# Routing weights that travel with the dispatched rows, and returning rows added by the gathering transfers

**Profiler page.** One profiled execution on the slowest core, in us unless ns is written; L12 is line 12 of the kernel. 1 busy time (PEld: TensorE's weight loads), 2 busy tenths in 40 slices (PEclk: granted clock), 3 DMA queues, 4 the chain that ended last, 5 costly groups with the idle time before them and its releaser, 6 DMA issues.

```text
span 1136.0 us, 19070 instructions
## 1 busy us (share of the span) xinstructions
PE 943.9 (83%) x5804; PEld 574.3 (51%) x5806; DVE 912.9 (80%) x1954; ACT 749.2 (66%) x1495; POOL 472.2 (42%) x506
## 2 busy tenths in 40 slices
PE   4652499999999879886888889999999997777885
PEld 2331388888888765442222255666666663222212
DVE  7799869999999956668999889876666668899933
ACT  5887378888888325310766666566666665887796
POOL 0169800000001401377776533444444434777772
PEclk9866699999999997886899999999999999899989
DMA  8800022112211111461575366677667763333322
GB/s 291 321 23 10 10 65 71 57 56 60 72 54 39 39 30 56 121 128 54 89 156 120 70 164 190 176 196 202 202 200 203 200 194 58 63 67 65 64 58 56
DMA packets 95021, 123.49 MB, mean 109 GB/s; under 512 B 17427, under 2 KB 69611, under 8 KB 94891
## 3 DMA queue, kind: packets, MB, share of 16 engines
q1 hardware_dynamic: 65421, 72.49, 22.3%
q0 software_dynamic: 18432, 44.07, 12.7%
q10 hardware_dynamic: 11070, 5.73, 6.2%
HBM read 79.49 MB, written 43.13 MB: 108 GB/s over the span
## 4 chain that ended last, share of the span: by engine, by line
PE 40%; DVE 22%; POOL 8%; ACT 7%; issue 7%; DMA 4%; SPq 1%; ACTq 0%; POOLq 0%; DVEq 0%
POOL arena L594 8%; DVE arena L1311 8%; PE psum L915 6%; PE psum L1154 6%; PE psum L1105 6%; DVE nmh L1544 5%; ACT arena L655 4%; PE psum L1061 4%; PE psum L1165 4%; DVE arena L1314 3%; PE psum L1086 3%; PE psum L1143 2%; PE psum L980 2%; DMA d_x<-xsT,slots 2%; DMA arena<-in_w 1%
## 5 line engine op out<-in xcount | busy, mean ns | idle before, releaser
L1544 DVE TENSOR_REDUCE nmh<-psum 128x1 f32<-128x512 f32 x512 | 328.9, 685 | 62.1 <-PE psum L1061 48.5
L655 ACT ACTIVATE arena<-arena,ABC 128x256 f32<-128x256 f32 x608 | 254.5, 496 | 50.3 <-PE psum L915 27.7
L915 PE MATMUL psum<-arena 128*128 128x256 f32 x1024 | 232.9, 387 | 15.7 <-DVE arena L1314 9.0
L1311 DVE SCALAR_TENSOR_TENSOR arena<-arena,decay 128x512 f32<-128x512 f32 x302 | 212.0, 741 | 15.9 <-ACT arena L655 15.5
L915 PEld LDWEIGHTS psum<-arena 128*128 128x128 f32 x1024 | 196.7, 194 | 45.3 <-DVE arena L1314 13.4
L583 POOL DMA_INDIRECT d_xs<-xsT,slots x128 | 125.4, 980 | 81.5 <-issue 43.3
L594 POOL DMA_INDIRECT arena<-d_ys,slots x128 | 124.0, 969 | 44.5 <-issue 38.7
L1061 PE MATMUL psum<-arena 51*128 51x512 bf16 x512 | 104.4, 400 | 36.8 <-DVE nmh L1544 34.5
L610 POOL DMA_DIRECT2D d_ys<-xsT x96 | 69.4, 723 | 140.9 <-ACT xsT L778 134.9
L1314 DVE TENSOR_SCALAR arena<-arena 128x512 f32<-128x512 f32 x304 | 114.7, 417 | 0.0
L567 POOL DMA_INDIRECT xnT<-d_y,slots x16 | 17.5, 1096 | 230.1 <-issue 230.1
(11 more groups left out here) (257 smaller groups left out, 1530.7 us busy)
## 6 DMA issues: line engine op xcount, KB each, us to landing
arena<-in_w SPq DMA_DIRECT2D x192, 152.0 KB, 3.3
d_xs<-zeros SPq DMA_DIRECT2D x50, 256.0 KB, 2.4
arena<-d_xs POOLq DMA_DIRECT2D x96, 128.0 KB, 3.6
d_ys<-xsT POOLq DMA_DIRECT2D x96, 128.0 KB, 3.2
corner_p<-d_runs ACTq DMA_DIRECT2D x27, 192.0 KB, 7.1
w_gu<-in_w_gu SPq DMA_DIRECT2D x13, 256.0 KB, 2.7
up<-in_w_gu SPq DMA_DIRECT2D x12, 256.0 KB, 2.7
d_parts<-arena SPq DMA_DIRECT2D x6, 512.0 KB, 2.6
```

The source lines that it names most:

```text
L655: last = sc.activation(of_state(w, c), both_ways(w, h), ACT.Copy, scale=ABC[:, 1, c:c + 1])
L915: last = pe.matmul(bank[5 + v % 2][:, 2 * h * P:2 * (h + 1) * P], diagC[:, c, :], of_state(w, c), start=(c == 0), stop=(c == CH - 1))
L1311: dve.scalar_tensor_tensor(cur, prev, decay[:, 0:1], cur, ALU.mult, ALU.add).then_inc(step, 1)
L1544: dve.tensor_reduce(nmh[:, n % 2, b * QT + q, a:a + 1], bank[(2, 3, 5)[u % 3]].rearrange("p (a n) -> p a n", a=1), X, ALU.max, negate=True ...
```

**Old kernel.**

- time, median of 3 runs: 1128.15 us (1127.5 to 1137.41)
- the profiled execution: its time, its span: 1137.89 us, 1136.0 us
- busy share of the span: PE 83%, DVE 80%, ACT 66%, POOL 42%
- first dispatching transfer (L583), last: 471.4, 639.1 us
- first turn of a pair's rows on TensorE (L1143), last: 652.6, 940.4 us
- first gather (L594): 953.89 us
- row maxima (DVE, L1544) at the same place of two heads, 16 steps apart, before the pairs: 565.52 and 589.29 us: 23.8 us
- one exponential (ACT, L757, 128x1024): 1.11 us
- from issue to landing of a gather: 2.5 us

**Task.**

```python
# second layer: x is 2 x 1024 x 128
xn = layernorm(x)
q, k, v = (split_heads(xn @ W + b) for W, b in ...)        # 16 heads of 8
att = softmax((q @ k.T + bias[relative position]) / (sqrt(128) * temp)) @ v
scores = sigmoid(xn @ gate_w.T)                            # 64 experts
topk_idx = top 8 of (scores + gate_bias), within the 4 best of 8 groups
topk_w = scores[topk_idx]; topk_w = 2.5 * topk_w / (sum(topk_w) + 1e-20)
rw = zeros(T, 64) with topk_w at topk_idx
expert_out = for each e: (silu(xn @ Wg[e].T) * (xn @ Wu[e].T)) @ Wd[e].T   # 128 -> 88 -> 128
routed = sum over e of rw[:, e] * expert_out[e]
shared = the same with one expert of width 176
out = x + att @ Wp + bp + routed + shared
```

**Patch.** A dispatched row is 192 numbers instead of 128: the token's 128 and its 64 routing weights, normalised beforehand (zero where the expert isn't chosen). When a pair's rows come in, two VectorE operations for each pair compare the expert numbers 1 to 64 with the tile's expert and multiply by the row's weights, and a reduction gives one weight for each row. The copy of the products out of PSUM is split in two and scales by it. Rows are loaded as two tiles of 128 rows, not as 128 pairs of neighbouring rows. The separate weight tables, the scalings and the additions after the gathers are gone; the 128 gathers add to the residual in memory (`compute_op=ALU.add`), choice by choice, at most 8 in flight, and the last four additions wait for them. The pairs are laid into 72 steps instead of 80. A semaphore is shared between two former uses (`cleared`).

```diff
-YBUFS = 6
+RETURNS = 8
 SQUARED = 10
 LAG = 28
 BLOCKS = HEADS * QT * 2
 STEPS = BLOCKS + LAG
-PAIRS_FROM, PAIR_STEPS = 100, 80
+PAIRS_FROM, PAIR_STEPS = 100, 72
 PAIRS_TO = PAIRS_FROM + PAIR_STEPS
 XBUFS, WBUFS, CORNERS = 5, 5, 4
 SHARED_AT = -2
 WCOLS = 2 * I1 + DIM
+ROW = DIM + E1
...
+        xnw = carve(TILES * ROW).rearrange("p (t d) -> p t d", t=TILES)
+        xn1, shares = xnw[:, :, 0:DIM], xnw[:, :, DIM:ROW]
+        numbers, of_pair = carve(E1), carve(MT)
+        picked = carve(4 * E1).rearrange("p (b a e) -> p b a e", b=2, a=2)
+        weight = carve(8).rearrange("p (b a) -> p b a", b=4)
...
-        m_x = act_flat[:, 0:XBUFS * 2 * P].rearrange("p (b i d) -> p b i d", b=XBUFS, i=2)
+        m_x = act_flat[:, 0:XBUFS * 2 * ROW].rearrange("p (b a d) -> p b a d", b=XBUFS, a=2)
...
-        d_xs = nc.dram_tensor("d_xs", (SLOTS * P, DIM), F32).ap()
+        d_xs = nc.dram_tensor("d_xs", (SLOTS * P, ROW), F32).ap()
...
-                sp.dma_start(d_xs[bass.ds(z * 4 * P, 4 * P)].rearrange("(p r) d -> p (r d)", p=P), zeros[:, :]).then_inc(xs_zero, 16)
+                sp.dma_start(d_xs[bass.ds(z * 4 * P, 4 * P)].rearrange("(p a r) d -> p a (r d)", p=P, a=2), zeros[:, 0:2 * ROW].unsqueeze(1).broadcast_to([P, 2, 2 * ROW])).then_inc(xs_zero, 16)
...
                     pool.indirect_dma_start(d_xs, bass.IndirectOffsetOnAxis(ap=slots[:, t, k:k + 1], axis=0),
-                                            xn1[:, t, :], None).then_inc(scattered, 16)
+                                            xnw[:, t, :], None).then_inc(scattered, 16)
 
             dispatch(len(rows))
-
-            returns = [(t, k) for t in range(TILES) for k in range(TOPK)]
-
-            def gather():
-                t, k = returns.pop(0)
-                if t >= YBUFS and k == 0:
-                    pool.wait_ge(y_used, t - YBUFS + 1)
-                pool.indirect_dma_start(ybuf[t % YBUFS][k], None, d_ys, bass.IndirectOffsetOnAxis(ap=slots[:, t, k:k + 1], axis=0)).then_inc(y_in[t % YBUFS], 16)
 
             def load_rows(p):
 
                 if p >= XBUFS:
                     pool.wait_ge(mxT_psum, p - XBUFS + 1)
-                pool.dma_start(m_x[:, p % XBUFS, :, :], d_xs[p * PW:(p + 1) * PW].rearrange("(p i) d -> p i d", i=2)).then_inc(mx_in[p % XBUFS], 16)
+                    pool.wait_ge(picked_ready, p - XBUFS + 1)
+                pool.dma_start(m_x[:, p % XBUFS, :, :], d_xs[p * PW:(p + 1) * PW].rearrange("(a p) d -> p a d", a=2)).then_inc(mx_in[p % XBUFS], 16)
...
-            pool.wait_ge(w8_ready, 1)
-            while returns:
-                gather()
+            pool.wait_ge(sdn_added, CHUNKS)
+            for n in range(TILES * TOPK):
+                k, t = divmod(n, TILES)
+                if n >= RETURNS:
+                    pool.wait_ge(y_in[n % RETURNS], 16 * (n // RETURNS))
+                pool.indirect_dma_start(resid[:, t, :], None, d_ys, bass.IndirectOffsetOnAxis(ap=slots[:, t, k:k + 1], axis=0),
+                                        compute_op=ALU.add).then_inc(y_in[n % RETURNS], 16)
...
-                sc.activation(m_xT[p % 2].rearrange("p (n i) -> p i n", i=2), bank[7][:, 0:PW].rearrange("p (i n) -> p i n", i=2), ACT.Copy).then_inc(mxT_ready, 1)
+                sc.activation(m_xT[p % 2], bank[7][:, 0:PW], ACT.Copy).then_inc(mxT_ready, 1)
 
             def gate_tanh(p):
 
@@ -775,28 +765,16 @@
                 sc.wait_ge(my_psum, p + 1)
                 if p >= 4:
                     sc.wait_ge(my_out[p % 4], 16 * (p // 4))
-                sc.activation(m_y[:, p % 4, :, :].rearrange("p a d -> p (a d)"), bank[7][:, PW:2 * PW], ACT.Copy).then_inc(my_ready, 1)
-
-            def scaled():
-
-                sc.wait_ge(w8_ready, 1)
-                for t in range(TILES):
-                    sc.wait_ge(y_in[t % YBUFS], 16 * TOPK * (t // YBUFS + 1))
-                    for k in range(TOPK):
-                        last = sc.activation(ybuf[t % YBUFS][k], ybuf[t % YBUFS][k], ACT.Copy, scale=w8[:, t, k:k + 1])
-                        if k == TOPK - 1:
-                            last.then_inc(y_scaled, 1)
-                        yield
-
-            products, made = scaled(), 0
+                sc.wait_ge(weight_ready, p + 1)
+                for a in range(2):
+                    last = sc.activation(m_y[:, p % 4, a, :], bank[7][:, PW + a * P:PW + (a + 1) * P], ACT.Copy, scale=weight[:, p % 4, a:a + 1])
+                last.then_inc(my_ready, 1)
...
-                last = pe.matmul(bank[1][0:1, (c + 1) * P:(c + 2) * P], exp_of[:, c:c + 1], ident[:, :], start=True, stop=True)
+                last = pe.matmul(bank[1][:, (c + 1) * P:(c + 2) * P], exp_of[:, c:c + 1].broadcast_to([P, P]), ident[:, :], start=True, stop=True)
...
+            link(dve.tensor_tensor_scan(numbers, ones64, ones64, 0.0, ALU.mult, ALU.add))
             dve.wait_ge(mask_ready, TILES // TB)
+            link(dve.tensor_tensor(shares, sc1, M, ALU.mult))
+            link(dve.tensor_reduce(den1[:, :], shares, X, ALU.add))
+            link(dve.tensor_scalar(den1[:, :], den1[:, :], 1e-20, None, ALU.add))
+            link(dve.reciprocal(den1[:, :], den1[:, :]))
+            link(dve.tensor_scalar(den1[:, :], den1[:, :], 2.5 * 0.5, None, ALU.mult))
+            link(dve.tensor_tensor(shares, shares, den1[:, :].unsqueeze(2).broadcast_to([P, TILES, E1]), ALU.mult))
...
+            link(dve.tensor_scalar(of_pair, bank[1][:, P:P + MT], 1.0, None, ALU.add))
             dve.tensor_copy(etab[:, :], bank[1][0:1, P:3 * P]).then_inc(etab_ready, 1)
-
-            def weights():
-
-                yield dve.tensor_tensor(rw, sc1, M, ALU.mult)
-                yield dve.tensor_reduce(den1[:, :], rw, X, ALU.add)
-                yield dve.tensor_scalar(den1[:, :], den1[:, :], 1e-20, None, ALU.add)
-                yield dve.reciprocal(den1[:, :], den1[:, :])
-                yield dve.tensor_scalar(den1[:, :], den1[:, :], 2.5 * 0.5, None, ALU.mult)
-                yield dve.tensor_tensor(rw, rw, den1[:, :].unsqueeze(2).broadcast_to([P, TILES, E1]), ALU.mult)
-                eq, eq_rw = cmp8b[0:2]
-                for t in range(0, TILES, 2):
-                    yield dve.tensor_tensor(eq, key[:, t:t + 2, :].unsqueeze(2).broadcast_to([P, 2, 8, E1]),
-                                            etop[:, t:t + 2, :].unsqueeze(3).broadcast_to([P, 2, 8, E1]), ALU.is_equal)
-                    yield dve.tensor_tensor(eq_rw, eq, rw[:, t:t + 2, :].unsqueeze(2).broadcast_to([P, 2, 8, E1]), ALU.mult)
-                    yield dve.tensor_reduce(w8[:, t:t + 2, :], eq_rw, X, ALU.add)
...
+            def picks(p):
+
+                dve.wait_ge(mx_in[p % XBUFS], 16 * (p // XBUFS + 1))
+                for a in range(2):
+                    last = dve.scalar_tensor_tensor(picked[:, p % 2, a, :], numbers, of_pair[:, 2 * p + a:2 * p + a + 1], m_x[:, p % XBUFS, a, DIM:ROW],
+                                                    ALU.is_equal, ALU.mult)
+                last.then_inc(picked_ready, 1)
+
+            def weights(p):
+
+                dve.wait_ge(picked_ready, p + 1)
+                if p >= 4:
+                    dve.wait_ge(my_ready, p - 3)
+                dve.tensor_reduce(weight[:, p % 4, :], picked[:, p % 2, :, :], X, ALU.add).then_inc(weight_ready, 1)
+
             def hidden_pair(p):
 
                 dve.wait_ge(mth_ready, p + 1)
                 dve.scalar_tensor_tensor(m_th[0:I1, p % 2, :], m_th[0:I1, p % 2, :], 1.0, bank[6][0:I1, 0:PW], ALU.add, ALU.mult).then_inc(ma_step, 1)
+                if p + 1 < PAIRS:
+                    picks(p + 1)
                 dve.wait_ge(ma_step, p + 1)
                 if p >= 2:
                     dve.wait_ge(my_psum, p - 1)
                 dve.tensor_tensor(m_h[0:I1, p % 2, :], m_th[0:I1, p % 2, :], bank[6][0:I1, PW:2 * PW], ALU.mult).then_inc(ma_ready, 1)
-
-            def routed():
-
-                for t in range(TILES):
-                    rows = arena[:, 3 * QUARTER + TOPK * DIM * (t % YBUFS):3 * QUARTER + TOPK * DIM * (t % YBUFS + 1)]
-                    dve.wait_ge(y_scaled, t + 1)
-                    n = TOPK * DIM // 2
-                    while n >= DIM:
-                        link(dve.tensor_tensor(rows[:, 0:n], rows[:, 0:n], rows[:, n:2 * n], ALU.add))
-                        n //= 2
-                        yield
-                    dve.tensor_tensor(resid[:, t, :], resid[:, t, :], rows[:, 0:DIM], ALU.add).then_inc(y_used, 1)
-                    yield
-
-            work = weights()
-            for _ in range(9):
-                link(next(work))
+                if p + 1 < PAIRS:
+                    weights(p + 1)
...
+                    picks(0)
+                    weights(0)
...
+                for t in range(TB * g, TB * (g + 1)):
+                    dve.wait_ge(y_in[t % RETURNS], 16 * (TOPK * TILES // RETURNS - 1 + t // RETURNS))
```

(3 more changed lines are left out.)

**Predicted.** TensorE was to pace the pairs, then attention and the GpSimd gathers, two chains of about equal length. Ends near 1117 and 1118 instead of 1136 gave 17 us off 1128.15: 1111 us, 8 times in 10 between 1095 and 1137.

**After the run.** The edit cost 5.1% of the run time.

The changed kernel takes 1192.13 us (median of 4 runs, 1191.87 to 1194.55) against 1132.22 us before (4 runs): the ratio is 1.051, 95% interval 1.0465 to 1.0554. It is slower by some 60 us where 17 us less were forecast. The kernel before itself varies (over all runs of this study six lie between 1122.9 and 1128.15 us and the others between 1135.79 and 1138.81, the profiled one among these), so small differences from it are read by their intervals. The profiled execution of the changed kernel has a span of 1192.7 us against 1136.0.

The account below looks back on a forecast made before the run.

Parts of the forecast that it names:

- The failed step: GpSimd's 128 gathers after the pairs: issued one every 1.27 us, starting near 950, the last near 1112.
- the rival outcome: Adding gathers hold GpSimd longer than copying ones: assumed 1.55 us each, 36 us more, about 1147 us; slower chance 0.20.
- The start of the gathers: After the pairs on GpSimd: gathers start near 950 instead of 953.9.
- the three small VectorE operations: Added on VectorE to each of 96 pairs: estimated 0.2 us each, 58 us in all.
- 10 us less: Stretch of the pairs: 8 attention steps move behind it, ending it about 10 us earlier if TensorE keeps its pace.
- took 6 back: Pairs: 6 us returned for two operations between the halves of each hidden product, VectorE near 35 of 40 us.
- The attention chain: After the pairs: 112 steps taking 157 us, then 10.2 us from last products to last L1663, ending about 1117.
- the forecast pace: Attention steps after the pairs: 84 at 1.49 us, 28 at about 1.13 us.
- the two chains: Rest of attention and 128 GpSimd gathers, about equally long after the pairs, meeting in the last additions to the residual.

**Why the prediction was wrong.**

The main cause of the slowdown is one term: an indirect gather that adds to its destination holds GpSimd 1.55 us, and one that copies 0.95 us. There are 128 of them, one after another, on the path to the end, and 128 x 0.596 us is 76.3 us. With the addition taken out and nothing else touched the changed kernel took 1115.84 us instead of 1192.13 (76.3 us less); with the addition put into the kernel before, that one took 1202.78 us with a span of 1201.0 instead of 1136.0.

- **The failed step: the price of an adding gather.** The forecast took the interval of the copying gathers, 1.27 us, for the adding ones, and so put the last one near 1112. It started at 1185.9. Nothing in the trace of before had priced an adding transfer; the number was carried over from another form of the instruction, and only the rival outcome spoke of a difference, with a chance of 0.20 for anything slower by over 1%. There too the size was wrong: 1.55 us was assumed for the whole interval, giving 1147 us. That the measured busy time is the same figure is a coincidence, as no row stood behind the assumption. It is the busy time alone; with the 0.30 us between two gathers the interval is 1.85 us, and 128 x (1.85 - 1.27) is 74 us and not 36. (Against the changed kernel's own copying gathers, at 0.952 us, it is the 76.3 us above.)
- **The start of the gathers: right by luck.** They were forecast near 950, because the pairs would end 4 us earlier, and began at 950.7, but the pairs did not end earlier: the three small VectorE operations of a pair take 0.274 us each, 79 us in all instead of 58, and the last pair's rows were turned at 940.5, as before (940.4), although the stretch has 8 attention steps fewer. The last pair's expert products were sent off to DRAM at 947.5 us in the changed kernel and at 947.4 in the one before. All of the 3.2 us that the gathers gained is a shorter wait for these products to land, 2.4 us instead of 5.8, which the forecast did not have. The pairs also began 2.1 us later, which the forecast had put at nothing: the weights are now made before the rows are sent out, the first dispatch left at 472.9 us instead of 471.4 and the last at 641.5 instead of 639.1, and the first turn came at 654.7 instead of 652.6.
- **Why the pairs didn't end earlier.** The forecast gave the pairs 10 us less and took 6 back for two VectorE operations put between the halves of each pair's hidden product, with VectorE near 35 of 40 us; VectorE was at 30.6 to 32.4 of 40 us from 680 to 920 us, and TensorE waited only 1.0 us from 700 to 900 us for VectorE's second half. TensorE, which was to keep its pace, did not: it was busy 183.3 of these 200 us instead of 191.0, and they held 66 pairs in either kernel, though with 98 instead of 110 row maxima beside them. The largest growth of its waits points to ScalarE: the copy of the products out of PSUM is now two of 0.364 us instead of one of 0.384, and TensorE's turning of the next rows waits for ScalarE's copies 11.6 us instead of 3.4. In the chain that ended last the waits for landing expert weights grew too, from 4.9% to 8.5% of 660 to 950 us, beside rows that are 1.5 times as long. All of this is read from the two traces, and no run tried any part of it alone, so the cause stays open. Waits for TensorE's turns and the copies, from 700 to 900 us, first before and then after:

```profile
L1143 PE MATMUL psum<-ident,arena 128*128 128x128 f32 x132 | 27.6, 291 | 3.8 <-ACT xsT L778 3.4
L778 ACT ACTIVATE xsT<-psum 128x256 f32<-128x256 f32 x65 | 25.0, 384 | 14.1 <-PE psum L1165 12.0
```

```profile
L1119 PE MATMUL psum<-ident,arena 128*128 128x128 f32 x132 | 27.5, 290 | 11.7 <-ACT xsT L770 11.6
L770 ACT ACTIVATE xsT<-psum,arena 128x128 f32<-128x128 f32 x134 | 42.0, 364 | 10.5 <-PE psum L1141 7.6
```

- **The attention chain: right within 4 us, and worth nothing.** It was forecast to end at about 1117, with its last products 10.2 us before that, near 1107. They started at 1102.74, 16.7 us earlier than before, and the output projection was ready at 1112. With the scalings and additions gone the steps after the pairs ran at the forecast pace, that of VectorE's row maxima before the pairs: from the last pair's products sent off, at 947.5, to the last row maximum, at 1072.9, are 125.4 us, and 84 steps at 1.49 us are 125. At the end VectorE stood idle for 61.21 us, until gathers had landed.
- **The sum without the failed step: 5 us off.** With copying gathers the two chains met near 1112 and the time was 1115.84 us; the forecast was 1111, with a range of 1095 to 1137. That run leaves out the addition in the transfers, and so the routed sum, and keeps all other work.
- **Split by parts.** The weights that travel with the rows and the shorter stretch of the pairs, with copying gathers and additions on VectorE, took 1121.77 us, ratio to the kernel before 0.9902 (0.9853 to 0.9951). With the additions moved into the transfers it is 1192.13 us: they are the whole loss and cancel that gain several times over.

The Trainium skill, page "DMA: Bandwidth & Descriptors", section "SWDGE vs HWDGE vs iDMA", says that for transfers issued by GpSimd software on that engine computes the descriptors. The trace agrees in that a gather is busy time of GpSimd, and the runs show that the addition lengthens that time. The same page, in "Anatomy of one DMA", calls descriptor generation a small, variable part of a transfer's fixed time. Here the measurement decides: 0.95 of the 2.5 us from the start of a copying gather's issue to its landing is issuing, 1.55 of 3.3 us for an adding one, and where 128 follow each other, one every 1.25 or 1.85 us, the issuing sets the time.

**What to carry to other kernels.**

An addition moved into an indirect transfer is not free: here it took 27 us of additions off VectorE and put 74 us on GpSimd, which was already one of the two long chains. With these additions left on VectorE the same kernel took 1121.77 us. Before moving work onto the engine that issues transfers, multiply that engine's time for this exact form of the instruction, plus the gap to the next one, by the count; if the trace has no such form, one run of the old kernel with that one operation added prices it. Halving the bytes of each row changed nothing (1.545 against 1.546 us), and halving the rows took an adding gather only from 1.549 to 1.413 us. Fewer gathers might help more, which no run here tried.

**What the runs showed of the hardware that was not expected.**

- Most of what the addition costs is GpSimd's issuing: from the start of the issue to landing a gather went from 2.5 to 3.3 us, and 0.6 of these 0.8 us are issuing, which went from 0.95 to 1.55 us. It is the same for rows of 64 and of 128 numbers (1.545 and 1.546 us).
- A copying gather of 64 rows takes 0.903 us and one of 128 rows 0.948 us. By a line through the two, an estimate, about 0.86 us of it doesn't depend on the rows.
- An adding gather moves the same bytes in more packets. These lines are of the queue that carries GpSimd's transfers in the changed kernel (packets, MB, share of the 16 engines' span), first with copying gathers, then with adding ones, and last with adding ones of half rows:

```profile
q0 software_dynamic: 22016, 54.56, 16.6%
q0 software_dynamic: 36352, 54.56, 18.7%
q0 software_dynamic: 36352, 50.36, 16.9%
```

The addition makes 14336 packets more, 112 for each gather, and the kernel before grew by as many when its gathers were made to add (18432 to 32768). With half rows, 256 bytes each, the page counts 33811 packets under 512 bytes instead of 17427, which is 128 more for each gather: one for each row. So an adding gather goes out as 128 packets, and a copying one, with 112 fewer, as 16 for its 128 rows. The packets' own time grew too, from 16.6% of 1115.6 us to 18.7% of 1192.7 us, which is 38 us on each of the 16 engines, or 0.3 us for each gather. Whether the packets are the cause of the longer issuing stays open: adding 64 rows instead of 128 halves them and still costs 0.51 us over copying instead of 0.60.
